# Graph attention on one core: the weight loads moved to SyncE's queue, and ScalarE's wait for the last stores of V moved to the end of the first head

## The chip, the cores and the metric

The kernel runs on one core of a Trainium2 chip. The metric is the device time of one execution in microseconds (us). A core has TensorE (PE, with its weight loads as PEld), VectorE (DVE), ScalarE (ACT), GpSimd (POOL) and SyncE (SP). DMAs are issued by SyncE or ScalarE and are carried by the core's 16 DMA engines.

## The reference

`x` is 6144x512, `adj` is a 6144x6144 adjacency matrix of int32, `W` is 8x512x64, `a1` and `a2` are 8x64. What is computed is one graph attention layer with 8 heads, a residual and a layer norm:

```python
h = jnp.einsum('ni,hif->hnf', x, W)
s1 = jnp.einsum('hnf,hf->hn', h, a1)
s2 = jnp.einsum('hnf,hf->hn', h, a2)
scores = jax.nn.leaky_relu(s1[:, :, None] + s2[:, None, :], negative_slope=0.2)
scores = jnp.where(adj[None] > 0, scores, NEG_BIG)
att = jax.nn.softmax(scores, axis=-1)
out = jnp.einsum('hnm,hmf->hnf', att, h)
out = jax.nn.elu(transpose and reshape of out to (N, 512))
x = _layernorm(x + out, axis=-1)
```

## The kernel before

The softmax is not computed element by element. exp(leaky_relu(s1+s2)) is a product of a factor of the row and one of the column, with another pair of factors on the other side of zero. So the kernel makes, for each head, a table V of scaled rows of h (one set for each sign, each as a high and a low half), compares the scores with zero, masks the comparison with the transposed adjacency, and lets TensorE sum V over the neighbours.

The work runs in three stages.

**Stage 1, the x tiles.** 48 tiles of x (128x512, 256 KB) come in through SyncE's queue into a ring of XR = 8 buffers. `load_x(t)` waits, from t = 8 on, until tile t-8 was transposed by TensorE (`x_turned`) and its row norms were taken by DVE (`x_normed`). TensorE transposes each tile in `turn_x` (line 1074) into one of two PSUM banks, and ScalarE copies it to `xT` (line 559). TensorE may be only two tiles ahead of ScalarE's copies (`xt_act`). From tile 13 on, behind every fourth tile, TensorE computes `scores(i)` (line 1084) with the small matrix `Wa`, which DVE makes from W, a1 and a2 in `make_wa` (lines 708 to 714). DVE runs `make_wa` when its loop is at t = 6, ahead of the norm of tile 6 (line 738), and it waits there for all six loads of W, a1 and a2 (`w_loaded`). ScalarE waits for the same loads at its t = 9, for `wsq` (line 562). The first two units of adj (1 MB each) are loaded behind x tiles 10 and 13; further units are cast by DVE (line 722) and transposed by DMA (line 374) as the stage goes on.

**Stage 2, the tiles of h.** For each of 48 tiles TensorE multiplies x by W (line 1124), ScalarE and DVE scale and split the result (lines 585 to 591, 785 to 798), and SyncE stores each pair of tiles to `v_scratch` in HBM (line 422), loads it back by thirds as V (line 415), and casts and transposes of adj go on in between. The staging buffers of these stores lie in `z`, `adjt` and `shared`, and `z` also holds `raw`, in which the sums of a head are joined later. Some comparisons of the first head (segments 0 to 2) are already made in this stage.

**Stage 3, the heads.** 6 blocks of rows times 8 heads make 48 heads of 6 segments. In a segment q ScalarE compares 6 or 7 tiles (line 540, `cmp_act`) and DVE the other 1 or 2 (line 809), DVE masks the result (`take_positive`, line 823, `pos_done`; `take_negative`, line 831, `neg_done`), and TensorE does 128 matmuls on it (line 1148). The comparisons have four buffers, so ScalarE may run ahead of TensorE. DVE's order in the first head is written out: `take_positive` of a segment, a cast of adj (line 722) in each odd segment, the comparison for the next segment, `take_negative`. A cast needs a landed adj unit and the transpose of two units before. At the end of a head ScalarE copies the first half of the sums (`low_parts`, line 615; it writes `raw`), DVE joins it (line 864, `evac_a`), and only then TensorE may start the next head. ScalarE does this behind segment 1 of the next head. The wait of ScalarE that stands between stages 2 and 3 is

```python
act.wait_ge(lo_made, 2 * NT)
for e in range(2):
    act.wait_ge(v_stored[e], NT // 4 * 16)
```

Each engine works through its own instructions in the order in which they are written; semaphores are all that ties the engines together.

Of the kernel before, what the change touches and what calls it, by code (L numbers as in the profile page):

```python
# [5 lines left out]
P = 128  # L6
# [35 lines left out]
def bass_gat(nc, x, adj, W, a1, a2, out):  # L42
    N, K = x.shape
    NH, _, D = W.shape
    NT = N // P
    KC = K // P
# [19 lines left out]
    with ctx:  # L66
# [3 lines left out]
        def sem(name):  # L70
            return ctx.enter_context(nc.semaphore(name))
# [21 lines left out]
        Wsb = shared[:, O_W:O_W + KC * K * 4].bitcast(F32).rearrange("p (c n) -> p c n", c=KC)  # L93
# [16 lines left out]
        av = adjt[:, o_a:o_a + 2 * K * 4].bitcast(F32).rearrange("p (s n) -> p s n", s=2)  # L110
# [91 lines left out]
        w_loaded = sem("w_loaded")  # L202
# [26 lines left out]
        lo_made = sem("lo_made")  # L229
        v_stored = [sem("v_stored0"), sem("v_stored1")]  # L230
# [101 lines left out]
        def early_unit(t):  # L332
            return (t - 11) // 4 if t >= 11 and t % 4 == 3 and (t - 11) // 4 <= EARLY else None
# [20 lines left out]
        def _(sp):  # L354
            def load_unit(g):
                if g >= 2:
                    sp.wait_ge(adj_cast, g - 1)
                b, k = g // UNITS, g % UNITS
                sp.dma_start(adj_in[:, g % 2], adj_r[b, :, :, k * 2 * P:(k + 1) * 2 * P]  # L359
                             ).then_inc(adj_loaded[g % 2], 16)  # L360

            def load_x(t):
                if t >= XR:
                    sp.wait_ge(x_turned, t - XR + 1)
                    sp.wait_ge(x_normed, t - XR + 1)
                sp.dma_start(xs[:, t % XR], x_pairs[t // 2, t % 2]).then_inc(x_loaded[t % XR], 16)
# [15 lines left out]
            def step(k):  # L382
                load_unit(k + 2)
                if k == 6:
                    sp.wait_ge(wn_ready, 1)
                if k == 10:
                    sp.wait_ge(x_normed, NT)
                if k == UNITS // 2:
                    sp.wait_ge(sc_ready, 4)
                if k == O_TOP // (2 * IB):  # L390
                    for e in range(2):
                        sp.wait_ge(v_stored[e], MOVED // 4 * 16)
                    sp.wait_ge(lo_made, 2 * MOVED)
                turn_unit(k)

            for t in range(NT):
                load_x(t)
                if t in (10, 13):
                    load_unit((t - 10) // 3)
                k = early_unit(t - XR - 1)  # L400
                if k is not None:
                    step(k)
# [68 lines left out]
            for n in range(NHEADS):  # L471
                b, h = n // NH, n % NH
# [64 lines left out]
        def _(act):  # L537
# [9 lines left out]
                act.copy(sT[0:2 * NH, i * 512:(i + 1) * 512].rearrange("r (q p e) -> r q e p", p=P, e=2),  # L547
                         ps[0:2 * NH, 4 + i % 2].rearrange("r (q e p) -> r q e p", e=2, p=P)).then_inc(s_copied, 1)

            for s, a in enumerate((a1, a2)):  # L550
                act.dma_start(av[:, s], a.rearrange("h f -> (h f)").partition_broadcast(P)).then_inc(w_loaded, 16)
            for c in range(KC):
                act.dma_start(Wsb[:, c].rearrange("p (h f) -> p h f", h=NH),
                              W[:, c * P:(c + 1) * P, :].rearrange("h p f -> p h f")).then_inc(w_loaded, 16)
            for t in range(NT):
                if t % 4 == 2 and t >= 14:
                    copy_scores((t - 14) // 4)
# [36 lines left out]
            for t in range(NT):  # L594
                h_tile(t)
                for q in range(MADE):
                    c = t - FIRST[q]
# [7 lines left out]

            def low_parts(n, half):
                if half == 0:
                    act.wait_ge(half_summed, n + 1)
                    if n:
                        act.wait_ge(added, n)  # L610
                else:
                    act.wait_ge(seg_used, (n + 1) * NSEG)
                banks = ps[:, 3 * half:3 * half + 3, 0:PER_BANK * REG].rearrange("p b (r f) -> p b r f", f=REG)
                dst = raw[:, 9 * half:9 * half + 9].rearrange("p (b r) f -> p b r f", b=3)
                act.activation(dst, banks[:, :, :, D1:REG], ACT.Copy, scale=1.0 / LO  # L615
                               ).then_inc(low_b if half else low_a, 1)
# [23 lines left out]
                act.activation(lx[i % 2], lx[i % 2], ACT.Identity, bias=lshift[:, i % 2:i % 2 + 1],  # L640
                               scale=lscale[:, i % 2:i % 2 + 1]).then_inc(ln_normed, 1)

            act.wait_ge(lo_made, 2 * NT)
            for e in range(2):
                act.wait_ge(v_stored[e], NT // 4 * 16)
            for n in range(NHEADS):
                b, h = n // NH, n % NH
                for s in range(NSEG):
                    if n or s >= MADE:
                        q = n * NSEG + s  # L650
                        if s == 0:
                            act.wait_ge(s1b_loaded[n % 2], (n // 2 + 1) * 16)
                        if q >= 4:
                            act.wait_ge(pos_used, q - 3)
                            act.wait_ge(neg_done, q - 3)
                        for c in ACT_TILES[s]:
                            if s == 2 and n and c == 2:
                                low_parts(n - 1, 1)
                            if q in LN_NORM and c == 3:
                                normalise_rows(LN_NORM[q])  # L660
                            if s == NSEG - 1 and n and c == 3:
                                negative_part(n - 1)
                            i = compare(n, s, c)
                        i.then_inc(cmp_act, 1)
                    if s == 1 and n:
                        low_parts(n - 1, 0)
            low_parts(NHEADS - 1, 0)
            negative_part(NHEADS - 1, 0, HALVES[0])
            low_parts(NHEADS - 1, 1)
# [610 lines left out]
```

## Time and profile before

| what | us |
|---|---|
| median of 3 runs | 2411.84 (2411.19 to 2413.12) |
| the profiled execution's own time | 2411.99 |
| its span in the trace | 2410.2 |
| TensorE busy in the span | 2356.2 |
| VectorE busy | 2225.2 |
| ScalarE busy | 2209.5 |

Times in the trace are counted from the start of the span. The 1.8 us between span and time lie outside of it. TensorE's matmuls overlap one another, so that its busy time says when it has work, not how fast it does it. In the rows below, a number in brackets at a row's end is the idle time of the engine just ahead of it, and behind the arrow stands what ended it. "SPq" and "ACTq" are the queues in which an engine issues DMAs.

### The profile page before, as it was taken

The page shows a single profiled execution, that of the slowest core. Times are in us where ns is not written, and L with a number is a line of the kernel's source. Part 1 is how long each engine was busy: PE and PEld are TensorE (multiplying, and loading weights), DVE is VectorE, ACT ScalarE, POOL GpSimd, SP SyncE. Part 2 cuts the span into 40 slices and gives each one's busy share as a digit, 9 for nine tenths or more (in the row PEclk, how much of TensorE's full clock was granted, in tenths as well). Part 3 has the DMA queues.
Part 4 walks back from the last instruction along what each step waited for, and adds up shares of the span by engine and source line. Part 5 has one row for each costly group of instructions (what it writes and reads, how often), then busy time and mean ns, then how long its engine had stood idle before and what let it go on. Part 6 is the DMA issues. An engine that isn't in the chain of part 4 may idle for free.

```text
span 2410.2 us, 83632 instructions
## 1 busy us (share of the span) xinstructions
PE 2356.2 (98%) x37640; PEld 2214.3 (92%) x37640; DVE 2225.2 (92%) x2086; ACT 2209.5 (92%) x2600; POOL 692.7 (29%) x688
## 2 busy tenths in 40 slices
PE   7999989999999999999999999999999999999996
PEld 3444589999999999999999999999999999999996
DVE  6477899999999999999999999999999999999996
ACT  3287799999999999999999999999999999999995
POOL 0000000000024352442533524425335244453550
PEclk9999999999999999999999999999999999999998
DMA  9699996776977768978678977788888889424221
GB/s 280 181 253 290 277 259 177 218 205 191 316 208 214 233 193 246 322 204 246 199 221 249 278 242 219 207 234 269 269 219 205 238 218 268 173 77 156 86 82 41
DMA packets 460488, 521.86 MB, mean 217 GB/s; under 512 B 208976, under 2 KB 381008, under 8 KB 441680
## 3 DMA queue, kind: packets, MB, share of 16 engines
q1 hardware_dynamic: 455680, 514.92, 73.9%
q8 instruction: 296, 4.85, 0.8%
q10 hardware_dynamic: 4448, 1.57, 0.3%
q14 instruction: 64, 0.52, 0.1%
HBM read 398.20 MB, written 80.48 MB: 199 GB/s over the span
## 4 chain that ended last, share of the span: by engine, by line
PE 82%; ACT 5%; DMA 3%; DVE 2%; SPq 1%; issue 1%; ACTq 0%; DVEq 0%
PE ps L1148 82%; ACT shared L540 4%; DMA v_scratch<-shared 1%; DMA v_scratch<-adjt 1%; SPq L374 1%; DMA v_scratch<-z 1%; DMA adjt<-adj_f 0%; DVE shared L823 0%; DVE shared L798 0%; ACT adjt L585 0%; DVE adjt L798 0%; SPq L359 0%; ACT shared L585 0%; DVE z L798 0%; DVE shared L809 0%
## 5 line engine op out<-in xcount | busy, mean ns | idle before, releaser
L1148 PE MATMUL ps<-shared 128*128 128x130 f16 x36864 | 2100.9, 220 | 10.7 <-DVE z L864 4.4
L1148 PEld LDWEIGHTS ps<-shared 128*128 128x128 fp8e4 x36864 | 2099.7, 97 | 12.5 <-DVE shared L823 7.8
L540 ACT ACTIVATE shared<-z,n 128x1024 int8<-128x1024 f32 x912 | 959.9, 1138 | 0.0
L540 ACT ACTIVATE shared<-s1b,n 128x1024 int8<-128x1024 f32 x899 | 946.6, 1139 | 8.6 <-DMA v_scratch<-shared 8.6
L823 DVE TENSOR_TENSOR shared<-shared,adjt 128x2048 int32<-128x2048 int32 x288 | 659.4, 2290 | 69.7 <-ACT shared L540 66.3
L831 DVE TENSOR_TENSOR shared<-shared,adjt 128x2048 int32<-128x2048 int32 x288 | 657.7, 2284 | 3.5 <-PE ps L1148 3.3
L1234 POOL TENSOR_SCALAR lt<-lmv 128x1 f32<-128x1 f32 x40 | 108.7, 2719 | 1490.8 <-DVE lmv L912 1490.8
L722 DVE TENSOR_SCALAR adj_f<-adj_in 128x2048 uint8<-128x2048 int32 x144 | 175.8, 1221 | 20.5 <-DMA adjt<-adj_f 20.3
L809 DVE TENSOR_SCALAR shared<-s1b,sc 128x1024 int8<-128x1024 f32 x253 | 180.7, 750 | 0.0
L1124 PE MATMUL ps<-shared 128*128 128x512 f32 x384 | 169.0, 600 | 4.7 <-ACT z L585 2.3
L809 DVE TENSOR_SCALAR shared<-z,sc 128x1024 int8<-128x1024 f32 x240 | 171.5, 749 | 0.0
L1124 PEld LDWEIGHTS ps<-shared 128*128 128x128 f32 x384 | 72.7, 191 | 99.4 <-issue 86.7
L615 ACT ACTIVATE z<-ps 128x585 f32<-128x585 f32 x96 | 63.3, 659 | 68.2 <-PE ps L1148 68.2
L1242 POOL TENSOR_TENSOR lt<-lt 128x1 f32<-128x1 f32 x120 | 120.4, 1003 | 9.4
L1240 POOL TENSOR_TENSOR lt<-lscale 128x1 f32<-128x1 f32 x120 | 119.9, 999 | 9.6
L1246 POOL TENSOR_TENSOR lscale<-lscale,lt 128x1 f32<-128x1 f32 x120 | 116.6, 971 | 10.0
L1244 POOL TENSOR_SCALAR lt<-lt 128x1 f32<-128x1 f32 x120 | 101.9, 849 | 10.5
L864 DVE TENSOR_TENSOR z<-ps,z 128x585 f32<-128x585 f32 x96 | 72.9, 759 | 9.5 <-ACT z L615 8.9
L1237 POOL TENSOR_SCALAR lscale<-lt 128x1 int32<-128x1 int32 x40 | 58.7, 1466 | 3.2
L874 DVE TENSOR_TENSOR z<-z,ac 128x1040 f32<-128x1040 f32 (+1 forms) x49 | 59.4, 1213 | 0.1
L585 ACT ACTIVATE z<-ps,z 128x64 f32<-128x64 f32 x192 | 41.7, 326 | 10.8 <-DVE z L785 10.8
L1084 PE MATMUL ps<-shared,Wa 128*16 128x512 f32 x96 | 45.0, 613 | 2.6 <-DVE Wa L714 2.6
(108 smaller groups left out, 766.3 us busy)
## 6 DMA issues: line engine op xcount, KB each, us to landing
shared<-v_scratch SPq DMA_DIRECT2D x144, 1040.0 KB, 7.7
adj_in<-in_adj_dram SPq DMA_DIRECT2D x144, 1024.0 KB, 8.0
adjt_scratch<-z SPq DMA_DIRECT2D x120, 256.0 KB, 7.3
adjt<-adjt_scratch SPq DMA_DIRECT2D x30, 1024.0 KB, 8.0
v_scratch<-z SPq DMA_DIRECT2D x12, 1040.0 KB, 7.5
z<-in_x_dram SPq DMA_DIRECT2D x48, 256.0 KB, 4.8
s1b<-negs_scratch SPq DMA_DIRECT2D x24, 512.0 KB, 6.5
z<-negs_scratch SPq DMA_DIRECT2D x24, 512.0 KB, 6.5
```

What stands on the lines that cost most here:

```text
L540: return act.activation(cmp_i8[(n * NSEG + s) % 4][:, c // 2, c % 2], s1b[n % 2], ACT.Sign, bias=n2[:, h, s * SEG + c:s * SEG + c + 1])
L722: dve.tensor_scalar(adj_f8[:, g % 2], adj_in[:, g % 2], 0.0, float(ONE_F8), ALU.is_gt, ALU.mult).then_inc(adj_cast, 1)
L809: i = dve.tensor_scalar(cmp_i8[q % 4][:, c // 2, c % 2], s1b[n % 2], sc[:, NH + h, s * SEG + c:s * SEG + c + 1], -1.0, ALU.is_lt, ALU.mult)
L823: dve.tensor_tensor(cmp32[q % 4], cmp32[q % 4], adjt32[:, s * SW:(s + 1) * SW], ALU.bitwise_and).then_inc(pos_done, 1)
L831: dve.tensor_tensor(neg32[s % 2], cmp32[q % 4], adjt32[:, s * SW:(s + 1) * SW], ALU.bitwise_xor).then_inc(neg_done, 1)
L1124: i = pe.matmul(ps[:, 2 + t % 4], xT[:, t, c], Wsb[:, c], start=(c == 0), stop=(c == KC - 1))
L1148: return pe.matmul(ps[:, r // PER_BANK, at:at + REG], m[:, c // 2, c % 2, t * P:(t + 1) * P], V[hp][:, s * SEG + c, sg], start=first, stop ...
L1234: pool.tensor_scalar(v, lmv[:, 1:2], EPS, None, ALU.add).then_inc(ln_step, 1)
L1240: pool.tensor_tensor(rr, r, r, ALU.mult).then_inc(ln_step, 1)
L1242: pool.tensor_tensor(rr, rr, half, ALU.mult).then_inc(ln_step, 1)
L1244: pool.tensor_scalar(rr, rr, 1.5, None, ALU.add).then_inc(ln_step, 1)
L1246: pool.tensor_tensor(r, r, rr, ALU.mult).then_inc(ln_step, 1)
```

## The change

The six loads of a1, a2 and the four chunks of W are no longer issued by ScalarE at its start. SyncE issues them between the first tiles of x: a1 and a2 behind tiles 1 and 2, W's chunks behind tiles 3 to 6. And ScalarE's wait for the last low halves and for the last stores of V, which stood ahead of its first comparison of stage 3, stands ahead of the first head's `low_parts`, the first instruction that writes where those stores read.

```diff
@@ SyncE
             for t in range(NT):
                 load_x(t)
+                if t in (1, 2):
+                    sp.dma_start(av[:, t - 1], (a1, a2)[t - 1].rearrange("h f -> (h f)").partition_broadcast(P)
+                                 ).then_inc(w_loaded, 16)
+                if t in (3, 4, 5, 6):
+                    c = t - 3
+                    sp.dma_start(Wsb[:, c].rearrange("p (h f) -> p h f", h=NH),
+                                 W[:, c * P:(c + 1) * P, :].rearrange("h p f -> p h f")).then_inc(w_loaded, 16)
                 if t in (10, 13):
                     load_unit((t - 10) // 3)
@@ ScalarE
-            for s, a in enumerate((a1, a2)):
-                act.dma_start(av[:, s], a.rearrange("h f -> (h f)").partition_broadcast(P)).then_inc(w_loaded, 16)
-            for c in range(KC):
-                act.dma_start(Wsb[:, c].rearrange("p (h f) -> p h f", h=NH),
-                              W[:, c * P:(c + 1) * P, :].rearrange("h p f -> p h f")).then_inc(w_loaded, 16)
             for t in range(NT):
@@ ScalarE, low_parts
                 if half == 0:
+                    if n == 0:
+                        act.wait_ge(lo_made, 2 * NT)
+                        for e in range(2):
+                            act.wait_ge(v_stored[e], NT // 4 * 16)
                     act.wait_ge(half_summed, n + 1)
@@ ScalarE
-            act.wait_ge(lo_made, 2 * NT)
-            for e in range(2):
-                act.wait_ge(v_stored[e], NT // 4 * 16)
             for n in range(NHEADS):
```

On SyncE, at the program's start, the queue stood and stands like this (z receives x, adjt receives a1 and a2, shared receives W):

```order
-L366 DMA z<-in_x_dram 128x512 x11
+L366 DMA z<-in_x_dram 128x512 x2
+L399 DMA adjt<-in_L_gnn_a_dram 128x512
+L366 DMA z<-in_x_dram 128x512
+L399 DMA adjt<-in_L_gnn_a_dram 128x512
+L366 DMA z<-in_x_dram 128x512
+L403 DMA shared<-in_L_gnn_W_dram 128x8x64
+L366 DMA z<-in_x_dram 128x512
+L403 DMA shared<-in_L_gnn_W_dram 128x8x64
+L366 DMA z<-in_x_dram 128x512
+L403 DMA shared<-in_L_gnn_W_dram 128x8x64
+L366 DMA z<-in_x_dram 128x512
```

The last chunk of W (not shown, the next row) goes behind seven tiles of x, and tiles 7 to 10, the first adj unit, tiles 11 to 13 and the second adj unit follow in the order they had.

On ScalarE, between stage 2 and stage 3 of the kernel before, the last tile of h (lines 585 to 591) is followed by the comparisons (line 540) of segments 3, 4 and 5 and of the second head:

```order
224 L585 ACTIVATE shared<-ps,z 128x64 [waits lo_made,vp_made]
226 L590 ACTIVATE shared<-shared 128x8x64 [waits h_free]
227 L591 ACTIVATE shared<-shared 128x8x64
228 L540 ACTIVATE shared<-s1b,n 128x1024 [waits v_stored1,v_stored0,lo_made]
229 L540 ACTIVATE shared<-s1b,n 128x1024 x5
230 L540 ACTIVATE shared<-s1b,n 128x1024 [waits neg_done,pos_used]
```

In the changed kernel the same place reads (comparisons are line 547 here, `low_parts` is line 621):

```order
224 L592 ACTIVATE shared<-shared 128x8x64 [waits h_free]
225 L593 ACTIVATE shared<-shared 128x8x64
226 L547 ACTIVATE shared<-s1b,n 128x1024 x6
227 L547 ACTIVATE shared<-s1b,n 128x1024 [waits neg_done,pos_used]
228 L547 ACTIVATE shared<-s1b,n 128x1024 x6
229 L547 ACTIVATE shared<-s1b,n 128x1024 [waits neg_done,pos_used]
230 L547 ACTIVATE shared<-s1b,n 128x1024 x5
231 L547 ACTIVATE shared<-z,n 128x1024 [waits neg_done,pos_used,s1b_loaded1]
232 L547 ACTIVATE shared<-z,n 128x1024 x6
233 L547 ACTIVATE shared<-z,n 128x1024 [waits neg_done,pos_used]
234 L547 ACTIVATE shared<-z,n 128x1024 x5
235 L621 ACTIVATE z<-ps 128x585 [waits v_stored1,half_summed,v_stored0,lo_made]
```

Segment 3's comparisons have no wait of their own left, and the waits on the stores stand 32 comparisons later, at the first `low_parts`.

## Rows read from the trace of the kernel before

**Rows 1.** The page: the span

```profile
span 2410.2 us, 83632 instructions
```

**Rows 2.** Stretches: busy us (instructions) of each engine, TensorE's granted clock, DMA share

```profile
28.40:31.70 3.30, 3.30 (x5) 0.60 (x4) 2.72 (x9) 0.00 (x0) 0.00 (x0) 0.50 0.71 220
33.00:90.00 57.00, 54.36 (x259) 25.94 (x256) 35.23 (x84) 22.08 (x41) 0.00 (x0) 1.00 1.09 323
90.00:104.00 14.00, 14.00 (x57) 5.22 (x57) 0.00 (x0) 2.85 (x6) 0.00 (x0) 1.00 0.00 1
334.00:2390.00 2056.00, 2054.07 (x36083) 2053.65 (x36081) 1976.22 (x1655) 1984.29 (x1998) 691.50 (x680) 1.00 0.73 211
```

**Rows 3.** Timeline of ScalarE, VectorE and TensorE at the start

```profile
1.64 9.88 ACTq L553 DMA_DIRECT2D shared<-in_L_gnn_W_dram  x4
18.32 2.29 DVE L708 SCALAR_TENSOR_TENSOR adjt<-shared,adjt 128x2048 f32<-128x2048 f32 x1 [4.74 <-DMA shared<-in_L_gnn_W_dram]
22.68 2.05 PE L1074 MATMUL ps<-id,z 128*128 128x128 f32 x12 [1.59 <-DMA z<-in_x_dram]
27.35 5.29 PE L1084 MATMUL ps<-shared,Wa 128*16 128x512 f32 x8 [2.62 <-DVE Wa L714]
35.03 3.61 PE L1084 MATMUL ps<-shared,Wa 128*16 128x512 f32 x8
```

**Rows 4.** DMA packets of 9 to 14 us (q1 SyncE's, q10 ScalarE's), then of 22 to 25 us

```profile
q1 hardware_dynamic: 840, 1.53, 87.0%
q10 hardware_dynamic: 974, 0.25, 22.6%
...
q1 hardware_dynamic: 961, 1.08, 108.6%
```

**Rows 5.** W's last chunk (line 553), then the tenth tile of x (line 366)

```profile
L553 ACTq DMA_DIRECT2D shared<-in_L_gnn_W_dram x1: 3797/3797/3797, 7.7 to 7.7; - x1
DMA to landing us min/median/max: 10.6/10.6/10.6
...
L366 SPq DMA_DIRECT2D z<-in_x_dram x1: 328/328/328, 9.0 to 9.0; - x1
DMA to landing us min/median/max: 7.3/7.3/7.3
```

**Rows 6.** Timeline at the first head: ScalarE, VectorE (line 823 and 864), TensorE

```profile
287.53 0.61 ACT L591 ACTIVATE shared<-shared 128x512 f16<-128x512 f32 x1
296.77 19.87 ACT L540 ACTIVATE shared<-s1b,n 128x1024 int8<-128x1024 f32 x19 [8.63 <-DMA v_scratch<-shared]
295.73 2.28 DVE L831 TENSOR_TENSOR shared<-shared,adjt 128x2048 int32<-128x2048 int32 x1
303.15 2.29 DVE L823 TENSOR_TENSOR shared<-shared,adjt 128x2048 int32<-128x2048 int32 x1 [5.14 <-ACT shared L540]
332.40 0.76 DVE L864 TENSOR_TENSOR z<-ps,z 128x585 f32<-128x585 f32 x1
305.50 15.97 PE L1148 MATMUL ps<-shared 128*128 128x130 f16 x256 [3.23 <-DVE shared L823]
323.11 7.50 PE L1148 MATMUL ps<-shared 128*128 128x130 f16 x128 [1.64 <-DVE shared L831]
```

**Rows 7.** Waits from 296 to 334 us: engine, what it waited for, us, times, longest

```profile
DVE shared L823 <- ACT shared L540: 8.0, 5, 5.1
PE ps L1148 <- DVE z L864: 2.8, 1, 2.8
```

**Rows 8.** Adj's transpose issued at 290.0 us, then the score row of head 1

```profile
L374 SPq DMA_TRANSPOSE adjt<-adj_f x1: 6659/6659/6659, 290.0 to 290.0; - x1
DMA to landing us min/median/max: 10.5/10.5/10.5
...
L467 SPq DMA_DIRECT2D z<-negs_scratch x1: 432/432/432, 297.8 to 297.8; - x1
DMA to landing us min/median/max: 10.2/10.2/10.2
```

## The prediction, made before the changed kernel ran

> **What bounds the kernel now.** I read the page for the span, then stretches of the whole run, then the waits and the timeline at the two places that the diff touches. In stage 3, from 334 us to 2390 us, TensorE is busy 2054.07 of 2056 us at the full granted clock, VectorE 1976.22 and ScalarE 1984.29 [rows 2]. So from 334 us on TensorE sets the time, and the other two have 3.5 to 4% to spare. What comes before it is a run-up: whatever makes TensorE start that stretch earlier moves the end by the same amount, since the rest of the program hangs on segment counts and not on the clock on the wall. The question is how much earlier each of the two edits brings it.
>
> At the start, TensorE's first scores (line 1084) begin at 27.35 us after 2.62 us of idle time that `Wa` ended [rows 3]. `Wa` comes from VectorE, which had idled 4.74 us for the last chunk of W when it began line 708 at 18.32 us [rows 3]. That chunk was issued at 7.7 us and landed 10.6 us later, at 18.3 [rows 5]. Behind 27.35 us TensorE hardly stops: 54.36 of 57 us busy from 33 to 90 us, and 14 of 14 from 90 to 104 us, where the DMA engines have nothing to do [rows 2]. So in stage 1 the landing of W starts a chain of VectorE and then TensorE, and the DMA's stock of work runs out before the chain ends.
>
> At the first head, ScalarE's last instruction of stage 2 ends at 287.53 + 0.61 = 288.14 us, and its first comparison starts at 296.77, after 8.63 us of waiting for a store to `v_scratch` [rows 6]. VectorE then waits five times for ScalarE's comparisons, 8.0 us in all, 5.1 of it the first time [rows 7], and TensorE waits 3.23 us (for segment 3), 1.64 us (segment 5) and 2.8 us (for the join of the first head's sums, line 864) [rows 6, 7].
>
> **The edit at the first head.** Without the wait ScalarE starts segment 3 at 288.14 instead of 296.77. A comparison costs 19.87 / 19 = 1.046 us [rows 6]. Segments 3, 4 and 5 have 6, 7 and 6 of them, so they end at 294.4, 301.7 and 308.0. The second head's first comparison needs its score row, which landed at 297.8 + 10.2 = 308.0 [rows 8]: just in time. Its two segments, 7 and 6 comparisons, end at 315.3 and 321.6.
>
> VectorE becomes the one that sets the pace. It finishes `take_negative` of segment 2 at 295.73 + 2.28 = 298.0 [rows 6], and ScalarE's segment 3 is there since 294.4. ScalarE's later results all come 8.6 us earlier than before, and VectorE can ask for them at most 8.0 us earlier, since that is all the waiting it had [rows 7]: so all five waits go, with 0.6 us to spare. One new wait is small: the cast behind segment 3 needs the transpose issued at 290.0, which landed at 300.5 [rows 8], and VectorE is ready for it at about 303.15 - 5.14 + 2.29 = 300.3 [rows 6], its instructions overlapping by a tenth. That takes up to 0.3 us back. So line 864 starts 8.0 - 0.3 = 7.7 us before its 332.40 [rows 6], at 324.7.
>
> Is TensorE ready by then? It has been busy until 305.50 - 3.23 = 302.27 and has segments 3 to 5 left, 15.97 + 7.50 = 23.5 us as they went before [rows 6], so it ends them at 325.8 at the latest. That is 0.1 us past the end of the join (324.7 + 0.76, and a fraction to start). TensorE's continuous stretch then begins about 7.6 to 7.7 us earlier. I take **7.7 us**. The upper bound is all three idle times of TensorE, 3.23 + 1.64 + 2.8 = 7.7, plus what segments 3 and 4 lose behind the idle time: 256 matmuls took 15.97 us, and 128 took 7.50 in the next row [rows 6], so 1.0 us; 8.7 in all. The lower bound is 2 us: DMA engines are shared, and if the score row or the transposed adj came 5 us later than before, ScalarE or VectorE would wait for it.
>
> The wait itself, at its new place, costs nothing: the stores landed at 296.77, and the first `low_parts` comes at about 321.6. Behind that instruction on ScalarE stand comparisons of the next segments; they are covered by the same 25 us.
>
> **The edit at the start.** Six DMA issues leave ScalarE. The four of W took it 9.88 us, from 1.64 to 11.52 [rows 3]. ScalarE's copies of the first x tiles come earlier, but that alone moves nothing: TensorE idled anyway before the first scores. On SyncE the same six stand ahead of tiles 7 to 10. What counts is when the last chunk of W lands. From 9 to 14 us the two queues shared the engines: SyncE's x got 1.53 MB, ScalarE's W 0.25 MB [rows 4]. W was served a little at a time while ten tiles of x went by: tile 9 landed at 9.0 + 7.3 = 16.3, two microseconds before W's last chunk [rows 5]. In one queue W's last chunk has seven tiles ahead of it, not ten. Three tiles of 256 KB fewer, at (1.53 + 0.25) MB in 5 us, 0.36 MB/us [rows 4], are 0.73 us each: 2.2 us. The tile that was already under way behind the tenth adds a part of another, so I take **2.3 us**: W lands at 16.0, `Wa` is done at 24.9 rather than 27.2. SyncE's queue alone moved 1.08 MB in 3 us later [rows 4], the same 0.36 MB/us, so one queue is not slower than two.
>
> The gain has a ceiling: the first scores also need TensorE's turn of tile 13. Before, those three turns (tiles 11 to 13) ended at 22.68 + 2.05 = 24.7 [rows 3], paced by landings. They keep their place behind the same bytes, so 27.35 - 24.7 = 2.6 us is the most. The floor is below nothing: the first scores took 5.29 us and the second 3.61 [rows 3], because from 28.4 to 31.7 us the granted clock was 0.50, that is 1.2 GHz [rows 2], after TensorE's 2.62 us of idle. In the changed kernel the turns are spread thinly from 6 us on, as tiles land, instead of packed. If the clock were low over the whole of the first scores and some turns behind them, that would cost up to the 1.7 us of [rows 3] once more. Range of this term: -1.7 to +2.6.
>
> Does it reach the end? `x_normed` of tile 6 stands behind `make_wa` on VectorE, so tile 14's load and the casts move with it, and with the DMA engines idle at 90 to 104 us [rows 2] nothing holds the chain back. Stage 2 begins with everything shifted alike.
>
> The Trainium skill ("DMA: Bandwidth & Descriptors", section "Issuing engines are not separate DMA queues") says that DMAs of all issuing engines end up on the same 16 DMA engines, and that starting them from several engines at once saves only the time of issue. That rule speaks against this edit: it would count no bandwidth gained and 9.88 us of issue added to SyncE. The trace agrees that nothing is gained in rate; by the rule alone the sum would be 7.7 us instead of 10.
>
> **Sum.** 7.7 + 2.3 = 10.0 us off the profiled execution's 2411.99 us (span 2410.2 [rows 1] and 1.8 around it), which is 0.15 above the median of the runs: **2402.0 us**.
>
> **Rivals.**
> 1. *The start gives nothing* (-1.7 to +0.8 us): six more issues in SyncE's queue make W as late as before, which is also what the skill's rule comes to, or the clock eats the gain. For it: the low clock at 28.4 us [rows 2]. Against it: three tiles fewer are ahead. Time 2403.5 to 2406, centre 2404.3.
> 2. *The first head's gain is cut by DMA.* The score row lands just when it is needed, and the cast waits already [rows 8]. Each microsecond later than 308.4 costs one. With 4 of the 7.7 us lost: 2406.
> 3. *ScalarE finds another wait* at 288 us and the moved wait was only the last to end. Order and code show none for segment 3. Time 2409.7, or 2412 with rival 1.
> 4. *Slower: the chunks of W hold up SyncE's queue.* If each of the four is issued only when the one ahead has landed, at 10.6 us [rows 5], W is there at 1.6 + 42.4 = 44 us at the earliest, 26 us late, with x tiles 4 to 13 and all their work behind it: 2411.99 - 7.7 + 26 = 2430. It decides from a landing of W at 18.3 + 7.7 + 4.8 = 30.8 us on. Against it: the four were issued within 9.88 us [rows 3], less than the 10.6 us that one took to land, so chunks were in flight together.
>
> **How the numbers follow.** The forecast (2399 to 2404): 0.60. Rival 1: 0.22. Rival 2: 0.12, a third of it still faster by more than 0.2%. Rival 3: 0.03. Rival 4: 0.03. A measurement of this kernel can tell about 0.2%, 4.8 us, from no change. Faster: 0.60 + 0.22 + 0.04 = 0.86; within 0.2%: 0.08 + 0.03 = 0.11; slower: 0.03. The range, 2398.5 to 2407, goes from both terms at their upper bounds (8.7 + 2.6, and the spread of the runs) to rival 2; it leaves out about 1.5 in 10.
>
> **What the profile after would show.** W's last chunk landing near 16 us and line 708's successor starting there; first scores near 25 us, with the low clock again about then; ScalarE's first comparison of stage 3 directly behind the last tile of h, without idle time; VectorE with no wait for ScalarE over 0.5 us until the first join; TensorE without the idle times of 3.23 and 1.64 us, and its start into the second head 10 us earlier, at 323.4. The prediction is wrong if TensorE starts the second head earlier by less than 6 us, or if it does start earlier and idles the time away before 2390 us.

## The result, and the profile after

The changed kernel takes 2400.51 us (median of 6 runs, 2397.58 to 2403.64) against 2411.04 us for the kernel before in the same session (6 runs, 2409.72 to 2413.12). The ratio is 0.996, with a 95% interval of 0.9948 to 0.9972: faster by 0.4%, 7 to 12.5 us. The prediction was 2402.0, in a range of 2398.5 to 2407. The profiled execution took 2400.28 us; its span is 2398.5 us against 2410.2 [rows 1]. Lines of the changed kernel are shifted: TensorE's transposes are line 1077, its scores 1087, its head matmuls 1151; VectorE's `make_wa` begins on 711, `take_positive` is 826, the join 867; ScalarE's comparisons are 547.

Stretches of the changed kernel, with the columns of [rows 2]:

```profile
25.60:28.80 3.20, 3.20 (x7) 1.04 (x8) 2.62 (x9) 1.06 (x2) 0.00 (x0) 0.50 0.94 309
33.00:88.00 55.00, 52.69 (x247) 24.89 (x245) 33.75 (x79) 20.63 (x38) 0.00 (x0) 1.00 1.11 323
90.00:102.00 12.00, 12.00 (x43) 3.74 (x41) 0.00 (x0) 2.23 (x4) 0.00 (x0) 1.00 0.00 0
322.00:2378.00 2056.00, 2054.10 (x36084) 2053.69 (x36082) 1975.70 (x1655) 1984.24 (x1998) 690.69 (x680) 1.00 0.73 211
```

The last row is the long stretch of stage 3. It is the same 2056 us with the same 2054.1 busy as from 334 to 2390 us before [rows 2], only 12 us earlier: nothing that was gained ahead of it was given back in it in this execution.

The start, as the timeline of VectorE and TensorE has it, then W's last chunk (line 403) and tile 13 of x (line 366) on SyncE's queue, each with its time to landing:

```profile
16.36 2.29 DVE L711 SCALAR_TENSOR_TENSOR adjt<-shared,adjt 128x2048 f32<-128x2048 f32 x1 [2.09 <-DMA shared<-in_L_gnn_W_dram]
20.77 4.47 DVE L717 TENSOR_REDUCE Wa<-adjt 128x32 f32<-128x2048 f32 x2
24.10 2.51 PE L1077 MATMUL ps<-id,z 128*128 128x128 f32 x12 [2.09 <-DMA z<-in_x_dram]
26.55 4.78 PE L1087 MATMUL ps<-shared,Wa 128*16 128x512 f32 x8
33.73 3.61 PE L1087 MATMUL ps<-shared,Wa 128*16 128x512 f32 x8
```

```profile
L403 SPq DMA_DIRECT2D shared<-in_L_gnn_W_dram x1: 435/435/435, 11.9 to 11.9; - x1
DMA to landing us min/median/max: 4.5/4.5/4.5
...
L366 SPq DMA_DIRECT2D z<-in_x_dram x1: 602/602/602, 16.6 to 16.6; - x1
DMA to landing us min/median/max: 8.9/8.9/8.9
```

W's last chunk lands at 16.4 us instead of 18.3 [rows 5], and `Wa` is done at 20.77 + 4.47 = 25.2. But the first scores do not begin until 26.55, right behind the transposes of tiles 11 to 13, which end at 24.10 + 2.51 = 26.6. Before, these ended at 24.7 [rows 3]; tile 13 now lands at 16.6 + 8.9 = 25.5, where it had landed at 17.4 + 6.6 = 24.0. The first scores start 0.8 us earlier, the second ones 1.3 us. Tile 13 in the kernel before:

```profile
L366 SPq DMA_DIRECT2D z<-in_x_dram x1: 554/554/554, 17.4 to 17.4; - x1
DMA to landing us min/median/max: 6.6/6.6/6.6
```

The first head, timeline of ScalarE, VectorE and TensorE, against [rows 6]:

```profile
283.97 0.61 ACT L593 ACTIVATE shared<-shared 128x512 f16<-128x512 f32 x1
284.49 19.86 ACT L547 ACTIVATE shared<-s1b,n 128x1024 int8<-128x1024 f32 x19
304.25 13.62 ACT L547 ACTIVATE shared<-z,n 128x1024 int8<-128x1024 f32 x13
```

```profile
292.17 2.28 DVE L834 TENSOR_TENSOR shared<-shared,adjt 128x2048 int32<-128x2048 int32 x1
294.37 2.28 DVE L826 TENSOR_TENSOR shared<-shared,adjt 128x2048 int32<-128x2048 int32 x1
296.57 1.22 DVE L725 TENSOR_SCALAR adj_f<-adj_in 128x2048 uint8<-128x2048 int32 x1
...
320.44 0.75 DVE L867 TENSOR_TENSOR z<-ps,z 128x585 f32<-128x585 f32 x1
```

```profile
283.45 37.11 PE L1151 MATMUL ps<-shared 128*128 128x130 f16 x648 [1.74 <-ACT shared L587]
321.45 2.74 PE L1151 MATMUL ps<-shared 128*128 128x130 f16 x45 [0.89 <-DVE z L867]
```

No row of ScalarE or VectorE carries an idle time. ScalarE goes from its last instruction of stage 2 into segment 3 without a stop. TensorE runs 37.11 us in one piece, where it had stopped twice, and waits 0.89 us for the join instead of 2.8. Before, from ScalarE's last end of stage 2 (288.14) to the join (332.40) it was 44.3 us [rows 6]; now, from 284.58 to 320.44, it is 35.9.

The span can be laid out by four marks: the first matmul with W, ScalarE's last end in stage 2, the start of the first join, the last matmul. In us:

| kernel | first matmul with W at | stage 2 | first head, to the join | join to last matmul | span |
|---|---|---|---|---|---|
| before | 104.6 | 183.5 | 44.3 | 2058.1 | 2410.2 |
| changed | 103.3 | 181.3 | 35.9 | 2058.1 | 2398.5 |
| difference | -1.3 | -2.2 | -8.4 | -0.1 | -11.7 |

What is left of the span, 19.7 us before and 20.0 us now, comes after the last matmul.

In this execution the start gave 1.3 us and the first head 8.4. The 2.2 us of stage 2 were forecast by nobody. The experiments had to say whether they belong to the change.

### The profile page after: what moved, and what is told of

Read it like the earlier page. It is cut to its first block, busy times and chain, and to the rows that moved or that the text cites. A ratio compares the mean times of both kernels' runs of the same rounds, so it can differ in the third digit from the quotient of the medians.

```text
span 2398.5 us, 83633 instructions
## 1 busy us (share of the span) xinstructions
PE 2355.0 (98%) x37640; PEld 2213.9 (92%) x37640; DVE 2223.6 (93%) x2086; ACT 2210.0 (92%) x2600; POOL 691.9 (29%) x688
## 4 chain that ended last, share of the span: by engine, by line
PE 82%; ACT 3%; DVE 1%; issue 1%; DVEq 0%; ACTq 0%
PE ps L1151 82%; ACT shared L547 3%; DVE shared L826 0%; DVE shared L834 0%; ACT adj_in L641 0%; DVE z L867 0%; DVE shared L812 0%; ACT shared L646 0%; DVE stats L920 0%; ACT z L630 0%; DVE z L877 0%; ACT z L621 0%; DVE adj_f L725 0%; DVE z L879 0%; DVE z L888 0%
## 5 line engine op out<-in xcount | busy, mean ns | idle before, releaser
L1237 POOL TENSOR_SCALAR lt<-lmv 128x1 f32<-128x1 f32 x40 | 96.6, 2415 | 1480.9 <-DVE lmv L915 1480.9
L1249 POOL TENSOR_TENSOR lscale<-lscale,lt 128x1 f32<-128x1 f32 x120 | 123.1, 1025 | 10.0
L1247 POOL TENSOR_SCALAR lt<-lt 128x1 f32<-128x1 f32 x120 | 117.9, 983 | 10.5
L587 ACT ACTIVATE z<-ps,z 128x64 f32<-128x64 f32 x192 | 41.7, 326 | 11.8 <-DVE z L788 11.7
L561 ACT COPY shared<-ps 128x512 f32<-128x512 f32 x48 | 26.6, 587 | 27.4 <-PE ps L1077 27.3
L1077 PE MATMUL ps<-id,z 128*128 128x128 f32 x192 | 33.0, 318 | 15.2 <-DMA z<-in_x_dram 8.8
```

What stands on the lines that cost most here:

```text
L1237: pool.tensor_scalar(v, lmv[:, 1:2], EPS, None, ALU.add).then_inc(ln_step, 1)
L1247: pool.tensor_scalar(rr, rr, 1.5, None, ALU.add).then_inc(ln_step, 1)
L1249: pool.tensor_tensor(r, r, rr, ALU.mult).then_inc(ln_step, 1)
```

## Experiments

Each kernel was timed in rounds beside the kernel before; the times are medians, with the ratio of that kernel to the one before and its interval. The median of the kernel before was 2412.1 to 2413.1 us in these later sessions. The diffs are shortened, and their comments name what is left out.

**The edit at the start alone.** The diff is the first two pieces of the change.

```diff
                 load_x(t)
+                if t in (1, 2): sp.dma_start(av[:, t - 1], ...)
+                if t in (3, 4, 5, 6): sp.dma_start(Wsb[:, t - 3], ...)
-            act.dma_start(...)   # a1, a2 and the four chunks of W
```

> The edit at the start alone; ScalarE's wait for V's stores stays ahead of its first comparison. The changed kernel's trace has three shares: 1.3 us earlier at the end of stage 1, 2.25 us more by the end of stage 2, 8.4 us more at the first head. Theory A (the 2.25 us of stage 2 are scatter of a DMA-bound stage and not caused by the edit): first scores at 26.5 us, stage 1 shifted by 1.3 us, stage 2 as long as before within 2 us, time 1.3 us under the kernel before, 2409.7, and the five runs do not move by 3.6 us together. Theory B (a stage 2 that starts 1.3 us earlier falls into a better phase with its DMAs, each time): 3.6 us under the kernel before, about 2407.5.

Measured: 2410.89 us against 2412.52, ratio 0.999 (0.9981 to 0.9999), 0.2 to 4.6 us.

```profile
16.71 2.29 DVE L710 SCALAR_TENSOR_TENSOR adjt<-shared,adjt 128x2048 f32<-128x2048 f32 x1 [2.12 <-DMA shared<-in_L_gnn_W_dram]
```

```profile
26.94 5.22 PE L1086 MATMUL ps<-shared,Wa 128*16 128x512 f32 x8
```

VectorE begins at 16.71 us, the first scores at 26.94. The first matmul with W comes at 104.15 us, only 0.5 us ahead of before, and stage 2 takes 183.3 us. The time alone would allow Theory B (3.6 us); the trace decides for Theory A, as stage 2 stayed as long as before. In this trace the start gave less than the 1.3 us that Theory A expected.

**The edit at the first head alone.**

```diff
                 if half == 0:
+                    if n == 0:
+                        act.wait_ge(lo_made, 2 * NT)
+                        for e in range(2):
+                            act.wait_ge(v_stored[e], NT // 4 * 16)
...
-            act.wait_ge(lo_made, 2 * NT)
-            for e in range(2):
-                act.wait_ge(v_stored[e], NT // 4 * 16)
```

> The edit at the first head alone; ScalarE issues the loads of a1, a2 and W as before. Theory A (the head's gain is VectorE's 8.0 us of waiting for ScalarE, whatever came before it): from ScalarE's last instruction of stage 2 to the first join 35.9 us, not 44.3, time 8.4 us under the kernel before, about 2402.6; with the start's edit alone the two sum to the change's gain within 1 us or so. Rival C (the head's gain needed the start's edit too, because the DMAs of the adj transposes came earlier against the head): VectorE waits for a transpose at the cast behind segment 3, and the gain is 7.7 us or less.

Measured: 2403.40 us against 2412.52, ratio 0.9965 (0.9951 to 0.9979), 5 to 12 us. ScalarE and VectorE in its trace:

```profile
287.36 0.61 ACT L591 ACTIVATE shared<-shared 128x512 f16<-128x512 f32 x1
287.88 19.86 ACT L540 ACTIVATE shared<-s1b,n 128x1024 int8<-128x1024 f32 x19
```

```profile
297.77 2.29 DVE L824 TENSOR_TENSOR shared<-shared,adjt 128x2048 int32<-128x2048 int32 x1
300.30 1.23 DVE L723 TENSOR_SCALAR adj_f<-adj_in 128x2048 uint8<-128x2048 int32 x1 [0.24 <-DMA adjt<-adj_f]
...
324.16 0.77 DVE L865 TENSOR_TENSOR z<-ps,z 128x585 f32<-128x585 f32 x1
```

From 287.97 to 324.16 it is 36.2 us: 8.1 less than before. Here the cast waits 0.24 us for the transpose of adj, the small wait that the prediction had priced at up to 0.3. The two edits alone give 1.6 and 9.1 us by the medians, 10.7 together; the change gave 10.5, and 8.8 when it was timed again (below). That fits with edits that add, but the intervals are several us wide: in time alone the start's share is not told from nothing beside the head's.

**The first adj unit behind tile 13.**

```diff
-                if t in (10, 13):
-                    load_unit((t - 10) // 3)
+                if t == 13:
+                    load_unit(0)
+                    load_unit(1)
```

> The changed kernel, with the first adj unit (1 MB) loaded behind x tile 13, together with the second, instead of behind tile 10. Theory D (at the start it is now tile 13 that holds the first scores: it landed at 25.43 us, and they began at 26.55, 1.3 us after Wa was there): tiles 11 to 13 land 2.9 us earlier, by the 1 MB that no longer stands ahead of them, the first scores begin at 25.4 us with Wa, 1.1 us earlier, and stage 1 ends about 1 us earlier than in the changed kernel, time 2399 to 2400. Rival E (Wa or the low clock holds the start): nothing moves, or the idle time ahead of the scores lengthens the stretch at the low clock and the 1 us is given back.

Measured: 2402.62 us, ratio 0.9961 (0.9947 to 0.9974). VectorE and TensorE:

```profile
16.44 2.29 DVE L712 SCALAR_TENSOR_TENSOR adjt<-shared,adjt 128x2048 f32<-128x2048 f32 x1 [2.34 <-DMA shared<-in_L_gnn_W_dram]
```

```profile
23.78 1.94 PE L1078 MATMUL ps<-id,z 128*128 128x128 f32 x8 [1.20 <-ACT shared L562]
25.65 5.25 PE L1088 MATMUL ps<-shared,Wa 128*16 128x512 f32 x8
33.30 3.18 PE L1088 MATMUL ps<-shared,Wa 128*16 128x512 f32 x7
```

With W as early as in the changed kernel, tile 13 landed at 22.3 us, and the first scores began at 25.65, 0.9 us earlier and within 0.4 us of `Wa` (25.3). So in the changed kernel it was tile 13 that held them: Theory D. What came last here was neither a landing nor `Wa`, but ScalarE: the transposes of tiles 12 and 13 waited 1.20 us for one of its copies and ended at 25.7 us. Rival E holds for the second half: the first scores took 5.25 us instead of 4.78, and of the 0.9 us only 0.4 were left at the second scores. Against the second trace of the changed kernel (below) those 0.4 us are gone too. The 5.25 us speak for the low clock, since the same matmuls took 3.59 us at the full one in two other variants. The views show 1.00 there, but the record of the clock in this trace begins only at 29.0 us (with the start alone at 30.2). At half speed it takes 2 x (5.25 - 3.59) = 3.3 us to lose the difference, so the low clock lasted until about 29.0 us, an estimate. In time the kernel is not told apart from the changed one.

**W behind tiles 6 to 9.**

```diff
-                if t in (3, 4, 5, 6):
-                    c = t - 3
+                if t in (6, 7, 8, 9):
+                    c = t - 6
```

> The changed kernel, with W's four chunks behind x tiles 6 to 9 instead of 3 to 6, still in SyncE's queue. Theory F (W lands by the bytes ahead of it in the one queue): three tiles more ahead of it, at 0.7 us each, W's last chunk at 18.4 us instead of 16.3, Wa at 27.3, first scores at 27.4 as in the kernel before, so the whole of the start's gain is gone: 0.8 us later at the first scores, 2401.3 and more. Rival G (what helped is that ScalarE was free of issuing, and copied the first tiles from 4.8 us on): the start's gain stays, first scores at 26.5 us.

Measured: 2404.73 us, ratio 0.9971 (0.9960 to 0.9983).

```profile
18.27 2.29 DVE L711 SCALAR_TENSOR_TENSOR adjt<-shared,adjt 128x2048 f32<-128x2048 f32 x1 [5.71 <-DMA shared<-in_L_gnn_W_dram]
```

```profile
27.51 4.10 PE L1087 MATMUL ps<-shared,Wa 128*16 128x512 f32 x8
```

VectorE begins at 18.27 us, as in the kernel before (18.32), although ScalarE is free of all issues: three tiles more ahead of W, and the gain of the start is gone. Theory F holds, G falls. In this trace the first head is 37.3 us long: VectorE's two casts waited 0.2 and 1.1 us for transposes of adj. That is the mechanism of the prediction's rival 2, at a third of its price of 4 us.

**The wait at segment 4.** Of the changed kernel, the wait moves ahead of the first comparison of segment 4:

```diff
                         q = n * NSEG + s
+                        if q == 4:
+                            act.wait_ge(lo_made, 2 * NT)
+                            for e in range(2):
+                                act.wait_ge(v_stored[e], NT // 4 * 16)
...
-                    if n == 0:      # ahead of low_parts, as in the change
```

> The changed kernel, with ScalarE's wait for the last low halves and V's stores ahead of its comparisons of segment 4 instead of ahead of the first low_parts. In the changed kernel the stores landed 8.05 us behind ScalarE's last instruction of stage 2, and segment 4's comparisons began 6.3 us behind it, so ScalarE stops for about 1.8 us. Theory H (VectorE sets the pace of the first head, and ScalarE is only about 0.5 us ahead of it, at segment 7): VectorE waits about 1.3 us, the first join comes 37.2 us behind ScalarE's last instruction of stage 2, not 35.9, and the time is 1.3 us over the changed kernel, 2402. Rival I (ScalarE has several us to spare, as its 8.6 us of lost waiting would suggest): the join stays at 35.9 us, no change in time. Rival J (ScalarE sets the pace): 1.8 us are lost in full.

Measured: 2405.39 us, ratio 0.9961 (0.9946 to 0.9976). ScalarE in its trace, and the join on VectorE:

```profile
287.88 0.61 ACT L593 ACTIVATE shared<-shared 128x512 f16<-128x512 f32 x1
288.40 6.34 ACT L547 ACTIVATE shared<-s1b,n 128x1024 int8<-128x1024 f32 x6
296.97 13.63 ACT L547 ACTIVATE shared<-s1b,n 128x1024 int8<-128x1024 f32 x13 [2.24 <-issue]
```

```profile
326.37 0.76 DVE L867 TENSOR_TENSOR z<-ps,z 128x585 f32<-128x585 f32 x1
```

ScalarE stops for 2.24 us. VectorE then waited 1.4 us for it, the cast 0.2 us for a transpose, and the join came 37.9 us behind stage 2, not 35.9. ScalarE has under 1 us to spare: Theory H, against I (several us) and J (all of 2.24). The time does not tell it from the changed kernel; the trace does.

**W one tile earlier, adj behind tile 13.**

```diff
-                if t in (1, 2):   # a1, a2
+                if t in (0, 1):
-                if t in (3, 4, 5, 6):   # W
+                if t in (2, 3, 4, 5):
```

> The changed kernel with both loads of adj behind x tile 13 and each of the loads of a1, a2 and W one tile of x earlier (a1 and a2 behind tiles 0 and 1, W behind 2 to 5). By the bytes ahead of W: one tile less, 0.7 us, so W's last chunk lands at 15.6 us, Wa is there at 24.5 and the first scores begin at 24.7 us, if tile 13 still lands at 22.3 as it did with adj behind it. Stage 1 then ends 0.5 to 0.7 us earlier than with adj moved alone. Rival: TensorE's low clock lasts to 29 us whatever starts, so that a start 0.9 us earlier only has more of the scores at the low clock, and half of it is given back. Against the kernel before 10 to 11.5 us, 2400 to 2402.

Measured: 2403.07 us against 2413.11, ratio 0.9954 (0.9940 to 0.9968); the changed kernel in the same session 2404.28, 0.9960 (0.9947 to 0.9974).

```profile
15.78 2.29 DVE L712 SCALAR_TENSOR_TENSOR adjt<-shared,adjt 128x2048 f32<-128x2048 f32 x1 [0.16 <-DMA shared<-in_L_gnn_W_dram]
```

```profile
24.80 3.59 PE L1088 MATMUL ps<-shared,Wa 128*16 128x512 f32 x8 [0.20 <-ACT shared L562]
```

The first scores begin 2.5 us earlier than before, and this time at the full clock, in 3.59 us instead of 5.29 [rows 3], so the second scores were 2.8 us earlier. Stage 1 ended 2.1 us earlier. Its ratio is the lowest of all, but its interval overlaps the changed kernel's. The first head took 38.0 us here: a cast of adj waited 2.1 us for a transpose, half of rival 2's price.

**The changed kernel again.**

> The changed kernel once more, unchanged, to see what scatters. In the traces so far stage 2 (from the first matmul with W to ScalarE's last instruction of it) took 183.5 us before, 181.3 in the changed kernel, 183.3, 183.7, 183.3 and 183.7 in the four others. If 181.3 is scatter, it is 183 to 184 us this time and the trace's span is about 2400.7; stage 1 shifted by 1 to 1.5 us and the first head 35.9 to 36.2 us long as before. If the change makes it so, it is 181 us again.

Measured: 2404.28 us against 2413.11, ratio 0.996 (0.9947 to 0.9974), 8.8 us by the medians.

```profile
26.35 4.33 PE L1087 MATMUL ps<-shared,Wa 128*16 128x512 f32 x8
```

Stage 1 ended 1.9 us ahead of before, stage 2 took 184.3 us, the first head 36.8 us (a cast waited 0.8 us), more than the 35.9 to 36.2 expected. ScalarE stopped 0.80 us for the second head's score row, the other half of rival 2, but VectorE did not wait for it. The span was 2401.0 us. So 181.3 us for stage 2 was scatter: the same program took 184.3 here, and nine other traces, of this and every other kernel, had 183.3 to 185.2.

**Two queues, with SyncE held.** Of the first head's edit alone; ScalarE issues the loads as before.

```diff
             for t in range(NT):
+                if t == 7:
+                    sp.wait_ge(w_first, 16 * 3)
                 load_x(t)
...
-   a1, a2 and W's first chunk: .then_inc(w_loaded, 16)
+   a1, a2 and W's first chunk: .then_inc(w_first, 16)
```

> The edit at the first head alone, with the loads of a1, a2 and W issued by ScalarE as in the kernel before, and SyncE holds tile 7 of x until a1, a2 and W's first chunk have landed (about 10 to 11 us; a semaphore of their own for these three). So W again has seven tiles beside it and not ten, but in a queue of its own. Theory K (the changed kernel's first scores are late against Wa because one queue carried the same bytes more slowly: 246 GB/s from 9 to 14 us against 356 with two queues, with SyncE stopped for 4 us at one issue): W's last chunk lands at 16 to 16.5 us, and tile 13 at 24.0 to 24.6 us, not at 25.1 to 25.4. Rival L (tile 13 is late because of the order, whichever queue carries it): tile 13 at 25.1 us or later here too. Rival M (W's landing does not depend on the tiles beside it): W at 18.3 as before.

Measured: 2403.32 us, ratio 0.9964 (0.9949 to 0.9978). Stretches, then tile 13:

```profile
9.00:14.00 5.00, 0.38 (x2) 0.41 (x3) 2.80 (x8) 2.36 (x3) 0.00 (x0) 1.00 1.13 309
```

```profile
L367 SPq DMA_DIRECT2D z<-in_x_dram x1: 328/328/328, 17.4 to 17.4; - x1
DMA to landing us min/median/max: 6.1/6.1/6.1
```

W's last chunk landed at 16.8 us, 1.5 us earlier than before, so it does depend on the tiles beside it (M falls), and tile 13 at 23.6 us, not 25.5: the order is nearly the same as in the changed kernel (tile 7 was issued at 11.3 us instead of 12.3), so rival L falls and Theory K has the direction right, though both landings lie outside its ranges (W later, tile 13 earlier). The first scores began at 25.97 us, 0.6 us earlier than in the changed kernel's first trace, although VectorE began 0.6 us later (16.94 us). This time they waited for `Wa` and ran at the full clock:

```profile
25.97 3.59 PE L1090 MATMUL ps<-shared,Wa 128*16 128x512 f32 x8 [1.14 <-DVE Wa L720]
```

## Why the prediction was right, and where a step missed

**What bounds the kernel** held: the 2056 us of stage 3 are the same to 0.03 us, and a shift ahead of them reached the end in full. From the join to the last matmul it was 2057.6 to 2058.2 us in eight of the ten traces, 2059.1 with adj behind tile 13 and 2059.7 with the wait at segment 4.

**The first head: forecast 7.7 us, measured 8.4 and 7.5 in the two traces of the changed kernel, and 8.1 with that edit alone.** The mechanism came out line by line: ScalarE without a stop into segment 3, all five of VectorE's waits gone, VectorE as the new pace, both early idle times of TensorE gone. One term was too small: that VectorE can ask "at most 8.0 us earlier" adds up idle times counted from an instruction's end. Instructions that do not wait start 0.08 us before that end (2.28 us long, 2.20 us apart in the rows above), and five waits gone give five such overlaps, 0.4 us: 8.4. The wait for a transpose, priced at 0.3 us, was 0 in the first trace of the changed kernel and 0.8 in the second, 0.2 with the edit alone, and 2.1 us in one variant: the step was right, but its size scatters more than the prediction allowed for it. The wait at segment 4 showed ScalarE's margin to be 2.24 - 1.4 = 0.8 us (forecast 0.6).

**The start: forecast 2.3 us, measured 1.3 and 1.9, with the edit alone 0.5.** The kernel with the wait at segment 4 has the same start and gained 0.2, and the kernel with the head's edit alone, whose start is the old one, came 0.4 earlier than before: the start gave 1 us or so, less than half the forecast, with a scatter as large. Two of the four traces lie in the range of rival 1 (-1.7 to +0.8). Its first reason, W as late as before, is ruled out (VectorE began at 16.4 to 16.7 us in all four, not 18.3); that the gain is lost on the way is not. In the kernel with the wait at segment 4 the second scores began at 33.20 us, 1.8 us earlier, and one tile of x at 71 us then took 1.15 us of that back, against "nothing holds the chain back". W landed at 16.4 us (forecast 16.0), and three tiles more ahead of it cost 1.9 us (forecast 2.2). The forecast counted with 0.36 MB/us, and from 9 to 14 us the queue carried 0.25, so that the near hit does not confirm the rate. The step that failed is the ceiling: "They keep their place behind the same bytes", so that tiles 11 to 13 would be transposed by 24.7 us. They were by 26.6: 1.4 us because tile 13 landed later, the rest because the transposes took 2.51 us instead of 2.05. Behind it stands a second sentence that failed: "so one queue is not slower than two". It was read off a stretch (22 to 25 us) in which only 24 of 961 packets were under 512 B. With W's short packets in it, the queue was slower. The DMA packets from 9 to 14 us, to be set beside [rows 4]:

```profile
DMA packets 2840, 1.23 MB, mean 246 GB/s; under 512 B 2547, under 2 KB 2547, under 8 KB 2840
q1 hardware_dynamic: 2840, 1.23, 99.7%
```

In these 5 us two queues had moved 1.78 MB, the one queue 1.23 (243 to 275 GB/s in four traces with this start). One likely reason is that W's packets now came in that stretch (2547 short ones against 1066); but with 2202 short ones two queues still carried 309 GB/s. Another may be in SyncE's queue, where the sixth tile of x held everything up for 4.05 us behind W's first two chunks:

```profile
5.54 0.67 SPq L403 DMA_DIRECT2D shared<-in_L_gnn_W_dram  x1
6.25 4.05 SPq L366 DMA_DIRECT2D z<-in_x_dram  x1
10.34 0.44 SPq L403 DMA_DIRECT2D shared<-in_L_gnn_W_dram  x1
```

Before, the issues of W were as slow (9.88 us for four [rows 3]), but in ScalarE's queue, and the tenth tile of x went out at 9.0 us [rows 5]; now tiles 7 to 10 went out from 12.3 us on. The Trainium skill's rule weighed in the prediction ("DMA: Bandwidth & Descriptors", section "Issuing engines are not separate DMA queues") says that a second issuing engine saves only time of issue. In these runs two queues in nearly the same order brought tile 13 in 1.5 to 1.9 us earlier than one (23.6 us against 25.1 to 25.5). How much of that is time of issue, and how much a higher rate, was not separated.

**The clock.** The prediction left it between -1.7 us and nothing. The granted clock was 0.50, 1.2 GHz, about the first scores in both traces of the changed kernel, but at 25.5 to 28.9 us in one and 24.4 to 27.8 in the other, so that the first scores took 4.78 and 4.33 us. With the head's edit alone it was low until 30.1 us; in two variants the scores ran at the full 2.4 GHz, in 3.59 us. With the start alone they took 5.22 us. With the wait at segment 4 they took 4.20 us. So with the same start the clock alone makes the gain vary by up to 1.0 us from one execution to the next.

**The sum.** 10.0 us were forecast and 10.5 measured (7 to 12.5), then 8.8 (6 to 13) in the repeat. In the profiled execution, 11.7 us of span split as 1.3 + 2.2 + 8.4 + 0.1 less 0.3 behind the last matmul; the 2.2 are scatter. TensorE started the second head at 321.45 us there, 12.0 us earlier, and 8.6 us earlier in the repeat (forecast 10). So the close agreement of 2402.0 with 2400.5 is in part luck: the start was 0.4 to 2.1 us too large, the head between 0.7 too small and 0.2 too large, and stage 2 scatters by more than either. Rival 1 is open for the size of the start, as said. Rival 2's waits are real, and took 0 to 2.1 us. Rival 3 is ruled out, as ScalarE went on without a stop. Rival 4 (chunks one after the other) is too: the second chunk was issued at 5.5 us, when the first had not landed (10.5 us), and the four landed 1.4 to 2.3 us apart.

## What to carry to other kernels

Ask of a wait which instruction behind it really needs it: 8 us of the 10 came from a wait that stood 32 comparisons too early, at the one place where the engine behind it set the pace of everything after. When a transfer is brought forward in a queue, work out what is behind it as well: the tile that was pushed back became the next thing that was late. VectorE had W 1.6 to 2.0 us earlier, and the first scores began only 0.4 to 1.0 us earlier. And compare repeated traces stage by stage before crediting a stage's difference to an edit; here one stage moved by 2 us on its own.

## What the runs showed of the hardware

From 9 to 14 us one queue with 2449 to 2731 packets under 512 B carried 243 to 275 GB/s; two queues carried 309 with 2202 such packets and 356 with 1066. In the changed kernel the issue of a tile of x behind W's first two chunks took 4.05 us, where the first tiles took 0.43. Three executions in which TensorE idled 2.81 us at the first join went on differently: in the kernel before and with the start alone at the full clock, and in the variant with the wait at segment 4 at 0.51 for 3.4 us:

```profile
328.10:331.50 3.40, 3.40 (x35) 3.40 (x33) 3.40 (x5) 3.40 (x5) 0.00 (x0) 0.51 1.07 408
```

In these 3.4 us TensorE did 35 matmuls, and 60 in the same length behind the join with the start alone. From the join to the last matmul this execution took 1.6 us more than the kernel before. So what an idle time of nearly 3 us costs afterwards was nothing twice, and about 1.6 us once.
